# Feature products of half the rows side by side, and one bank for the neighbour work

**Profiler page.** How to read it: one execution, slowest core, us unless ns; L and a number is a source line. 1 busy time by engine, 2 the same in 40 slices (tenths; PEclk the granted TensorE clock), 3 DMA queues, 4 the chain that set the end, 5 groups by cost and what they waited for, 6 DMA issues and landing times.

```text
span 1519.8 us, 25559 instructions
## 1 busy us (share of the span) xinstructions
PE 1394.5 (92%) x7774; PEld 939.2 (62%) x7775; DVE 768.9 (51%) x2481; ACT 645.5 (42%) x1286; POOL 465.7 (31%) x505
## 2 busy tenths in 40 slices
PE   3899998999999999999978999998999999799994
PEld 2788887566676676676634555555555555466663
DVE  5466676410000000010456787887879787556443
ACT  1343433412212211212355665656475756455553
POOL 5436623220000000003256343424333121126555
PEclk9899999899999999999988999999999999999997
DMA  6301101433423423423010310101012013225331
GB/s 234 101 12 53 34 29 32 157 110 118 142 86 111 148 86 98 161 86 100 15 52 26 132 43 29 43 29 44 29 43 70 1 43 112 74 63 170 90 88 39
DMA packets 74288, 119.03 MB, mean 78 GB/s; under 512 B 10115, under 2 KB 56946, under 8 KB 73043
## 3 DMA queue, kind: packets, MB, share of 16 engines
q1 hardware_dynamic: 58754, 81.14, 17.0%
q0 software_dynamic: 15440, 36.73, 7.5%
HBM read 81.91 MB, written 41.07 MB: 81 GB/s over the span
## 4 chain that ended last, share of the span: by engine, by line
PE 74%; DVE 11%; issue 6%; ACT 4%; POOL 1%; DMA 1%; DVEq 0%; POOLq 0%; ACTq 0%; SPq 0%
PE banks L1593 15%; PE banks L1582 15%; PE banks L1381 5%; PE banks L1670 4%; PE banks L516 4%; PE banks L1684 4%; PE banks L1416 4%; PE banks L1440 4%; PE banks L1393 3%; PE banks L533 2%; PE banks L574 2%; PE banks L584 2%; PE banks L542 2%; PE banks L1449 1%; PE banks L1482 1%
## 5 line engine op out<-in xcount | busy, mean ns | idle before, releaser
L1593 PE MATMUL banks<-lin_w_area,all_big 128*128 128x256 f32 x1024 | 225.7, 381 | 2.4 <-ACT all_big L1886 1.3
L1582 PE MATMUL banks<-lin_xT_area,lin_w_area 128*128 128x512 f32 x512 | 226.0, 599 | 2.0 <-ACT lin_xT_area L1895 1.5
L1886 ACT ACTIVATE all_big<-banks,all_b1T 128x512 f32<-128x512 f32 x128 | 87.8, 687 | 319.4 <-PE banks L1582 319.4
L1593 PEld LDWEIGHTS banks<-lin_w_area,all_big 128*128 128x128 f32 x1024 | 193.2, 190 | 32.6 <-issue 5.6
L1582 PEld LDWEIGHTS banks<-lin_xT_area,lin_w_area 128*128 128x128 f32 x512 | 97.9, 192 | 118.4 <-issue 94.3
L1747 ACT ACTIVATE lin_w_area<-banks,all_f_shift,all_f_scale 128x512 f32<-128x512 f32 x128 | 99.6, 778 | 147.3 <-PE banks L1381 146.0
L2292 DVE TENSOR_TENSOR lin_y_area<-banks,lin_b_area 128x256 f32<-128x256 f32 x64 | 27.2, 425 | 193.9 <-PE banks L1593 193.9
L1309 POOL DMA_DIRECT2D out_moe<-lin_y_area x16 | 12.3, 768 | 367.4 <-issue 367.4
L1393 PEld LDWEIGHTS banks<-lin_w_area 64*128 64x128 f32 x512 | 41.3, 188 | 132.0 <-issue 106.1
L1393 PE MATMUL banks<-lin_w_area 64*128 64x256 f32 x512 | 92.2, 432 | 31.4 <-DVE lin_x_area L2052 31.2
L2045 DVE TENSOR_TENSOR lin_w_area<-lin_w_area 128x512 f32<-128x512 f32 x128 | 113.0, 883 | 10.2 <-ACT lin_w_area L1749 6.4
(11 more groups left out here) (329 smaller groups left out, 2526.3 us busy)
## 6 DMA issues: line engine op xcount, KB each, us to landing
lin_w_area<-in_L_ffn_W_dram SPq DMA_DIRECT2D x32, 1024.0 KB, 7.7
rows_moe<-lin_w_area SPq DMA_DIRECT2D x8, 1024.0 KB, 11.7
lin_x_area<-rows_moe SPq DMA_DIRECT2D x16, 512.0 KB, 9.3
out_moe<-lin_y_area POOLq DMA_DIRECT2D x16, 512.0 KB, 9.1
lin_xn<-rows_moe SPq DMA_DIRECT2D x39, 128.0 KB, 2.1
all_big<-in_L_ffn_expert_w_dram SPq DMA_DIRECT2D x8, 512.0 KB, 7.2
lin_y_area<-all_h SPq DMA_DIRECT2D x8, 512.0 KB, 3.9
lin_late_area<-in_L_ffn_expert_w_dram SPq DMA_DIRECT2D x8, 512.0 KB, 6.0
```

Of the source, the lines that this page charges most:

```text
L1582: ins = pe.matmul(H_BANKS[n % 2], W1[q][:, k, n * P:(n + 1) * P], mxT[q][:, k, :], start=k == 0, stop=k == DC - 1)
L1593: ins = pe.matmul(Y_BANKS[t % 2][:, 0:D], hT[q][:, k, t * P:(t + 1) * P], W2[q][:, k, :], start=k == 0, stop=k == HC - 1)
L1886: act.activation(hT[q][:, n, :], H_BANKS[n % 2], ACT.Gelu, bias=c.b1T[:, bass.ds(e * HC + n, 1)])\
```

**Timings so far.**

| | us | |
|---|---|---|
| median of three executions | 1517.3 | 1515.9 to 1519.43 |
| profiled execution | 1521.74 | span 1519.8 |
| TensorE busy in the span | 1394.5 | 92% |
| VectorE busy | 768.9 | 51% |
| ScalarE busy | 645.5 | 42% |
| GpSimd busy | 465.7 | 31% |
| first and last feature product start | 761.4 and 1301.8 | the attention stage |

**Task.**

```python
# 16 heads of 16 numbers, omega: [2 nodes, 16 heads, 16, 32 features]
qkv = layernorm(h) @ w_qkv.T + b_qkv
def features(z):                                   # z: queries or keys of a head
    zn = z / maximum(norm(z), 1e-12)
    proj = einsum('bhtd,rhdm->rbhtm', zn, omega)   # 64 features a head
    poly = proj ** 2 / sqrt(32)
    prf = exp(clip(proj * sqrt(2 s) - s, -20, 20)) / sqrt(32)
    return poly * prf * sqrt(quad_weights)
# causal: out[t] = sum over u <= t of (qf[t].kf[u]) v[u] / sum over u <= t of qf[t].kf[u]
h = h + out @ w_out.T + b_out
# then: logits = layernorm(h) @ gate_w.T, softmax, the best expert of a token
```

**Modification.** The rows of `w_qkv` are laid out anew, so that a block of 128 turned rows holds the queries of four heads (rows 0 to 63) and the keys of the same heads (rows 64 to 127). `turn_z` turns them so, and the product of a unit becomes two: queries with rows 0 to 63, keys with rows 64 to 127, each 256 columns, each into a bank of its own. ScalarE reads both banks in one instruction. The second bank is taken from E: neighbour work has one bank, except in the first preparation and the last finish, and its pieces are spread out one or two to a unit, each waiting for the one before to be taken out of the bank. The router's product now gives tokens by experts directly (no transposes, no copy between), and in most pairs it and the ranks go to an unused corner of a score bank.

```diff
-    E = (c.bank[1], c.bank[7])
-    F_BANK, A_BANKS, AV_BANK = c.bank[0], 2, c.bank[6]
+    F_BANKS, F_PARTS, A_BANKS, AV_BANK = (c.bank[0], c.bank[1]), c.ps[:, 0:2, 0:T], 2, c.bank[6]
+    BOTH, ONE = (c.bank[7], c.bank[1]), (c.bank[7], c.bank[7])
+    def prepare_banks(j):
+        return BOTH if first(j) else ONE
+    def finish_banks(j):
+        return BOTH if is_last(j) else ONE
+    def corner(u, n):
+        return c.bank[A_BANKS + 2 * (u % 2)][:, 3 * P:3 * P + n]
...
         def products(j, q, u):
-            pe.matmul(F_BANK, c.omega[:, g, :], zT[parity(q, u)][:, p, g // HALF, :],
-                      start=True, stop=True).then_inc(s["f_made"], 1)
+            at = g // 2 % 2 * T
+            for part in two:
+                r = slice(BLOCK * HD * part, BLOCK * HD * (part + 1))
+                ins = pe.matmul(F_BANKS[part][:, 0:T], c.omega[r, g, :],
+                                zT[parity(q, u)][r, p, g // HALF, at:at + T], start=True, stop=True)
+            ins.then_inc(s["f_made"], 1)
...
+        def make_qk(j, p, t):
+            bank = prepare_banks(j)[t]
...
+            elif not first(j):
+                pe.wait_ge(s["qk_ready"], j * 4 + 2 * p + t)
...
+        def turn_z(j, p, k, finish=False):
...
+            for half in two:
+                for t in range(TT):
+                    col = (2 * k + half) * P
+                    ins = pe.transpose(bank[:, half * T + t * P:half * T + (t + 1) * P],
+                                       qk[:, p, t, col:col + P], c.ident[:])
...
-        def router(j):
+        def router(j, out):
             pe.wait_ge(s["x2T_ready"], turn(j, 1))
-            for p in two:
+            for n in range(PT):
+                t = n % TT
                 for k in range(DC):
-                    ins = pe.matmul(E[0][0:EXP, p * T:(p + 1) * T], c.gateT[:, k, :], x2T[p][:, k, :],
-                                    start=k == 0, stop=k == DC - 1)
-            ins.then_inc(s["lT_made"], 1)
-
-        def turn_logits(j):
...
+                    ins = pe.matmul(out[:, n * EXP:(n + 1) * EXP], x2T[n // TT][:, k, t * P:(t + 1) * P],
+                                    c.gateT[:, k, :], start=k == 0, stop=k == DC - 1)
             ins.then_inc(s["l_made"], 1)
...
         def pair(j, q, place, finish, prepare, after):      # TensorE
...
+                in_corner = None
+                if place and u == 3:
+                    def in_corner():
+                        ranks(j - 2, corner(u + 2, (PT + 1) * EXP))
+                if finish and prepare and u == 15:
+                    def in_corner():
+                        router(j - 1, corner(u + 2, PT * EXP))
                 if u + 2 < UNITS or prepare:
-                    scores(j, u + 2)
-                if finish and u + early == 15:
-                    turn_logits(j - 1)
-                values(j, q, u)
-                if prepare and u == (7 if opening else 1):
-                    make_qk(j + 1, 0)
-                if prepare and u == (8 if opening else 3):
-                    make_qk(j + 1, 1)
...
+                    scores(j, u + 2, in_corner)
...
+                elif prepare:
+                    if u in (1, 2, 3, 4):
+                        make_qk(j + 1, (u - 1) // 2, (u - 1) % 2)
+                    if u in (5, 6):
+                        make_v(j + 1, u - 5)
+                    if u in (10, 11, 12, 13):
+                        turn_z(j + 1, (u - 10) // 2, (u - 10) % 2, finish)
+                if finish:
+                    if u == 7:
...
+                        spread_dens(j - 1, 0)
+                    if u in (8, 9):
+                        project(j - 1, 1 - q, u - 8)
+                    if u + early == 14:
+                        turn_x2(j - 1, 1)
...
+                values(j, q, u)
...
         def feature_parts(j, u):                            # ScalarE
-            act.activation(ex[u % RING][:], F_BANK, ACT.Exp, scale=c.f_scale[:], bias=c.f_shift[:])\
+            act.activation(parts_of(ex[u % RING]), F_PARTS, ACT.Exp, scale=c.f_scale[:], bias=c.f_shift[:])\
                 .then_inc(s["ex_ready"], 1)
...
         def pair(j, q, placing, finish, prepare, after):    # VectorE
             for u in range(UNITS):
-                mask(j, u)
+                mask(j, u, keep_ranks if placing and u == 5 else None)
+                if finish and u == 8:
+                    divide(j - 1, 1 - q, 1)
...
                 if u + 3 < UNITS or prepare:
                     features(j, u + 3)
...
+                if prepare and not opening and u in (1, 2, 3, 4):
+                    add_bias(j + 1, (u - 1) // 2, (u - 1) % 2)
...
+                if prepare and not opening and u in (5, 6):
+                    add_v_bias(j + 1, 1 - q, u - 5)
+                if finish and u == 7:
+                    divide(j - 1, 1 - q, 0)
+                if finish and u in (8, 9):
+                    add_output(j - 1, u - 8)
...
-                if prepare and u in ((7, 8) if opening else (2, 4)):
-                    add_bias(j + 1, u - 7 if opening else u // 4)
```

More of the change, by code:

```diff
@@ L799, in place @@
             dve.wait_ge(s["r_made"], j + 1)
-            pair_places(dve, step, w, 2, c.base0, c.bank[X[1]], GROUP, CAP, EXP * CAP, s["slots_ready"])
+            pair_positions(dve, step, w, c.base0, c.bank[X[1]])
+            pair_places(dve, step, w, 2, GROUP, CAP, EXP * CAP, s["slots_ready"])
         def order_groups():
@@ L1469, in spread_dens @@
-        def spread_dens(j):
-            pe.wait_ge(s["den_known"], j + 1)
-            for p in two:
-                for k in range(DC):
[L1473 to L1489, removed]
-        def router(j):
+        def turn_x(j, p):
+            if p == 0:
+                pe.wait_ge(s["x_ready"], j + 1)
+            elif not first(j):
+                pe.wait_ge(s["xT_ready"], turn(j, 0))
+            turn_tiles(pe, c, prepare_banks(j)[p], xn[:, p * TT:(p + 1) * TT], DC).then_inc(s["x_turned"], 1)
@@ new lines, in make_qk @@
+        def make_qk(j, p, t):
+            bank = prepare_banks(j)[t]
+            if p == 0 and t == 0:
+                pe.wait_ge(s["xT_ready"], turn(j, 0 if first(j) else 1))
+            elif not first(j):
+                pe.wait_ge(s["qk_ready"], j * 4 + 2 * p + t)
+            elif p == 0:
+                pe.wait_ge(s["xT_ready"], turn(j, 1))
+            else:
+                pe.wait_ge(s["qk_ready"], t + 1)
+            for k in range(DC):
+                ins = pe.matmul(bank, xT[p][:, k, t * P:(t + 1) * P], c.wqkvT[:, k, 0:2 * D],
+                                start=k == 0, stop=k == DC - 1)
+            ins.then_inc(s["qk_made"], 1)
@@ new lines, in make_v @@
+        def make_v(j, p):
+            bank = prepare_banks(j)[p]
+            if first(j):
+                pe.wait_ge(s["qk_ready"], 3 + p)
+            elif p == 0:
+                pe.wait_ge(s["qk_ready"], j * 4 + 4)
+            else:
+                pe.wait_ge(s["v_ready"], turn(j, 0))
+            for t in range(TT):
+                for k in range(DC):
+                    ins = pe.matmul(bank[:, t * D:(t + 1) * D], xT[p][:, k, t * P:(t + 1) * P],
+                                    c.wqkvT[:, k, 2 * D:3 * D], start=k == 0, stop=k == DC - 1)
+            ins.then_inc(s["v_made"], 1)
@@ new lines, in turn_z @@
+        def turn_z(j, p, k, finish=False):
+            bank = prepare_banks(j)[k]
+            pe.wait_ge(s["z_ready"], turn(j, p))
+            if first(j) and p:
+                pe.wait_ge(s["zT_ready"], k + 1)
+            elif first(j):
+                pe.wait_ge(s["v_ready"], turn(j, k))
+            elif p or k:
+                pe.wait_ge(s["zT_ready"], j * 4 + 2 * p + k)
+            elif finish:
+                pe.wait_ge(s["o_added"], j - 1)
+            else:
+                pe.wait_ge(s["v_ready"], turn(j, 1))
+            for half in two:
+                for t in range(TT):
+                    col = (2 * k + half) * P
+                    ins = pe.transpose(bank[:, half * T + t * P:half * T + (t + 1) * P],
+                                       qk[:, p, t, col:col + P], c.ident[:])
+            ins.then_inc(s["z_turned"], 1)
@@ new lines, in spread_dens, with project @@
+        def spread_dens(j, p):
+            bank = finish_banks(j)[p]
+            if p == 0:
+                pe.wait_ge(s["den_known"], j + 1)
+            elif not is_last(j):
+                pe.wait_ge(s["ctxT_ready"], turn(j, 0))
+            for k in range(DC):
+                ins = pe.matmul(bank[:, k * T:(k + 1) * T], sel[:, 2 * p + k, :], rden[:], start=True, stop=True)
+            ins.then_inc(s["den_spread"], 1)
+        def project(j, q, p):
+            bank = finish_banks(j)[p]
+            pe.wait_ge(s["ctxT_ready"], turn(j, p if is_last(j) else 1))
+            if p and not is_last(j):
+                pe.wait_ge(s["o_half"], j + 1)
+            for t in range(TT):
+                for k in range(DC):
```

(196 more changed lines are left out.)

190 lines of the change are left out of this document (72 added, 118 removed).

**Effect.** The edit cost 5.1% of the run time.

The changed kernel takes 1595.2 us (median of four, 1593.4 to 1598.7) against 1517.4 us: 1.0513 times as long, 95% interval 1.0497 to 1.0529, that is 78 us slower. The forecast was 1479 us.

The account below looks back on a forecast made before the run. The prediction took TensorE to set the attention stage's pace, with VectorE next at 3.56 us a unit limiting the gain. It took 0.3 us off each of 128 units, 38 us from 1517.4: 1479 us, between 1462 and 1502.

Parts of the forecast that it names:

- 0.55 us had been expected: Attention stage, feature product on TensorE: the two half products run side by side in about 0.55 us.
- 0.45 to 0.5 us (58 to 64 us in all): Attention stage, feature product: saving per unit, 58 to 64 us over 128 units if TensorE alone set the pace.
- VectorE now waits for a piece before its next mask: Attention stage, VectorE: waits for neighbour work before masking, so the unit can't shrink to 3.9 us everywhere; no separate price.
- The rival: Attention stage: one bank chains TensorE, VectorE, mask, scores; 80 units lose 0.5 us, 48 gain 0.45: 1535 us; slower 0.06.
- 0.3 us less per unit: Attention stage: net gain taken per unit, with VectorE at 3.56 us a unit; 128 x 0.3 = 38 us.

**Why the prediction was wrong.**

**The cause of the 78 us.** The change moved VectorE's taking of each piece of queries, keys, values and output (a part of the neighbour work) into the unit in which TensorE makes it, ahead of the next mask. The steps of a unit then run one after the other over two engines: mask, scores, piece, take, mask. VectorE's waits for these pieces went from 39.8 to 125.2 us and TensorE's wait for masks from 31.2 to 108.5 us. With the takes of queries, keys, values and output put one unit later, behind the mask, and nothing else altered, the kernel took 1511.1 us instead of 1595.2 us. The same shift the other way, put alone into the kernel before the change, made that one 30 us slower (1547.9 against 1518.4 us).

**What was right.** The two half products do run side by side: the scores start 0.51 us after the product starts, 0.55 us had been expected, and a product costs TensorE 0.73 us instead of 1.07. Over the execution its groups shrank from 72.1 + 68.8 to 47.7 + 45.9 us, 47 us less; that is 0.37 us a unit, somewhat under the 0.45 to 0.5 us (58 to 64 us in all) that the prediction put down. The Trainium skill, "TensorEngine Tiling (Array Packing)", Gotcha 1: PSUM Pressure, says that different row tiles write to different banks and cannot use the same one at once. By that rule the second half product needs a bank of its own, which is the one that the neighbour work gave up; no run here tried both halves in one bank.

**The step that failed: "VectorE now waits for a piece before its next mask", priced at 0.15 us a unit.** The prediction named two waits. That of the pieces for the one bank to be emptied was to fall beside other work, and next to none shows: TensorE stood 0.1 us in all ahead of the pieces of queries and keys, with the takes early and late. That of VectorE for a piece was seen too, but priced at only about 0.15 us a unit, by taking 0.3 us of the 0.45 saved. A wait that closes a loop can't be priced as an average. TensorE's wait for masks grew by 77.3 us, 0.6 us a unit. In one unit of the trace, the piece came 2.8 us after VectorE was free; a choice of experts of 2.4 us on VectorE, which before had run while TensorE made a product, scores and values, then stood behind it with TensorE empty for most of it; the two made this unit 8.66 us long instead of 4.49. Units 1 to 9 of that pair, those with the pieces, lost 12.5 us together, 1.4 us each.

**The rival.** The prediction's strongest way to the other side was this loop, at 0.5 us for each unit with neighbour work and 0.06 for slower. It had the right engines and too small a price, and it blamed the one bank, which the loop does not need: the early takes cost 30 us with two banks, and with late takes one bank took 1511.1 us.

**The term "0.3 us less per unit" was also wrong where there is no loop.** Units 10 to 13 of that pair take 3.84 to 3.96 us after and 3.84 to 3.99 us before. VectorE's timeline of unit 11 after the change, and TensorE's waits for the masks of units 11 and 12 (L2129 mask, L2115 and L2120 features, L112 to L2165 the norm, L1413 scores):

```profile
1063.26 0.69 DVE L2129 TENSOR_TENSOR lin_x_area<-banks,all_causal 128x512 f32<-128x512 f32 x1
1063.86 0.42 DVE L2115 TENSOR_SCALAR lin_w_area<-lin_w_area 128x512 f32<-128x512 f32 x1
1064.32 0.69 DVE L2120 TENSOR_TENSOR lin_w_area<-lin_w_area 128x512 f32<-128x512 f32 x1
1064.93 0.16 DVE L112 TENSOR_SCALAR lin_norm_rstd<-lin_norm_var 128x4 int32<-128x4 int32 x1
...
1067.14 0.16 DVE L2165 SCALAR_TENSOR_TENSOR lin_shift<-lin_norm_mv,lin_norm_rstd 128x4 f32<-128x4 f32 x1
1067.22 0.69 DVE L2129 TENSOR_TENSOR lin_x_area<-banks,all_causal 128x512 f32<-128x512 f32 x1
...
1064.09 0.71 PE L1413 MATMUL banks<-lin_w_area 64*128 64x256 f32 x4 [0.90 <-DVE lin_x_area L2129]
...
1068.06 0.71 PE L1413 MATMUL banks<-lin_w_area 64*128 64x256 f32 x4 [1.03 <-DVE lin_x_area L2129]
```

The same waits of the scores (L1393) before the change:

```profile
1036.10 0.71 PE L1393 MATMUL banks<-lin_w_area 64*128 64x256 f32 x4 [0.39 <-DVE lin_x_area L2052]
...
1040.02 0.71 PE L1393 MATMUL banks<-lin_w_area 64*128 64x256 f32 x4 [1.15 <-DVE lin_x_area L2052]
```

VectorE runs from mask to mask without a gap, before as after; its chain of twelve small instructions of the norm sets this unit. In units 10 to 13 TensorE waited 0.78, 0.39, 1.15 and 0.24 us for the mask before, 2.6 us together, and waits 1.70, 0.90, 1.03 and 0.90 us now, 4.5 us together: the 1.4 us that four products save turned into a wait, and some more with them. TensorE was the busiest engine of the stage as a whole and still not the bound of these units.

**The clock.** In the prediction the clock had no term. TensorE ran dry more often, and after such a stretch its next work ran for the most part at the lower of its two levels, 1.2 and 2.4 GHz: the granted clock was 0.57 from 1012 to 1016 us, after 2.88 us without work, and a piece took 3.52 us instead of 1.98. The stage's mean fell from 0.98 to 0.93. The Trainium skill, "TensorE: Matmul & The Clock Gate", HAM oscillation, describes waits of the engine, there for transfers, that bring its clock down again and again; the trace agrees, here with waits for masks. The clock does not explain the loss: with the takes one unit later it was 0.94 still, at 1511.1 us. And with three extra products in most of the units that carry pieces it rose to 0.96 with the time at 1596.8 us, though these products took time of their own.

**What stays open.** With the takes one unit later the kernel gains 7 us on the one before, not the 38 forecast. Units bound by VectorE may account for a part, the clock of 0.94 (0.98 before) and a wait for masks of 46.9 us (31.2 before) for another; how much each takes was not separated. Nor was it separated why the early takes cost 84 us in the changed kernel and 30 us in the one before: the number and size of the pieces, their place ahead of the values, and the one bank all differ.

**What to carry to other kernels.**

Where two engines hand work back and forth in program order, ask of each moved instruction what the consumer will do next: a take that stands ahead of the instruction that the producer waits for closes a loop, however short the take is. Take the result one step later, behind that instruction, and a single bank can be enough. And look for the bound unit by unit: an engine that is busiest over a stage gains nothing in the units that another engine sets.

**What the runs showed of the hardware.**

Two products of 64 rows and 256 columns on the two row halves, each into its own bank, let the next group start after 0.51 us, where after one product of 128 rows and 512 columns (1.02 us long) it started after 0.95 us; made to wait for each other they cost 1.42 us of TensorE a unit against 0.73. The size of the clock's effect had not been expected: at a granted clock of 0.57 a group of four records of 128x512 took 3.52 us, and 1.98 us at 1.00.
